# Copying the split Q and K terms straight from SBUF into interleaved score stacks

### Which function is being tuned?

```python
qh = heads(x @ Wq.T + bq); kh = heads(ctx @ Wk.T + bk); vh = heads(ctx @ Wv.T + bv)
attn = where(mask == 0, -1e9, qh @ kh.T / sqrt(8))
x1 = layernorm(merge(softmax(attn) @ vh) @ Wo.T + bo + x) * gamma + beta

q = heads(rmsnorm(x1) @ Wq1.T); kn = rmsnorm(ctx); k, v = heads(kn @ Wk1.T), heads(kn @ Wv1.T)
w = where(abs(pos - idx) <= 1, relu(q @ k.T / sqrt(8)) ** 2, 0)
out = x1 + merge(w / max(sum(w), 1e-6) @ v) @ Wo1.T
```

### What does the change do?

The stack rows are reordered to half, dimension, term: row 64e + 8d + i holds term product i of dimension d in half e. Since the projections' columns lie in the order half, dimension, pair of heads, one term is one transfer of 128 KB from SBUF to the 16 stack rows i, i + 8, and so on; the scratch in DRAM is gone. Rows 6 and 7 of each eight are constants: the stacks are filled once with 0 (qst) and 1 (kst) on DVE, and the mask row and the two maxima rows take their places by transfers. Groups g >= 2 are prepared from step 8g - 16, eight steps later than before. For groups 0 and 1 the residues go to DVE; the padding of V is filled at POOL's start; group 0's mask is loaded straight to 128 partitions.

```diff
-    E_ROWS = 6 * HD
     HALF = 64
-    MASK_ROW = E_ROWS
-    M_ROW = E_ROWS + 1
-    A_ROWS = E_ROWS + 1
-    B_ROWS = E_ROWS + 3
+    MASK_ROW = 6
+    M_ROW = HALF - 2
+    A_ROWS = HALF - 2
+    B_ROWS = HALF
...
     def prep_slot(g):
-        return (-16, -12)[g] if g < 2 else 8 * g - 24
+        return (-16, -12)[g] if g < 2 else 8 * g - 16
...
-        q_scr = [dram(f"q_scr{i}", [3, D, GT], BF16) for i in range(2)]
-        k_scr = [dram(f"k_scr{i}", [3, D, GT], BF16) for i in range(2)]
...
-            def write_q(g, i):
-                if g >= 2 and i == 0:
-                    sp.wait_ge(q_st[(g - 2) % 3], 16 * Q_READS * ((g - 2) // 3 + 1))
-                sp.dma_start(q_scr[g % 2][i], q3[:, i, :]).then_inc(q_wr[i], 16)
-
-            def write_k(g, i):
-                if g >= 2 and i == 0:
-                    sp.wait_ge(k_st[(g - 2) % 3], 16 * K_READS * ((g - 2) // 3 + 1))
-                sp.dma_start(k_scr[g % 2][i], k3[:, i, :]).then_inc(k_wr[i], 16)
-
-            def rows_d(scr, i, n, e):
-                return scr[i:i + n, HALF * e:HALF * (e + 1), :].rearrange("t (d a) n -> t d (a n)", a=T)
-
             def stack_free(g):
                 if g >= 3:
                     sp.wait_ge(b_ps, 8 * (g - 2))
-
-            def read_q(g):
-                stack_free(g)
-                p = g % 3
-                for i, (at, n) in enumerate(((0, 3), (3, 2), (5, 1))):
-                    sp.wait_ge(q_wr[i], 16 * (g + 1))
-                    for e in range(2):
-                        lo = HALF * e + HD * at
-                        sp.dma_start(qst[p][lo:lo + HD * n, :, :].rearrange("p t n -> p (t n)"),
-                                     rows_d(q_scr[g % 2], i, 1, e).to_broadcast([n, HD, T * GT])).then_inc(q_st[p], 16)
-
-            def read_k(g):
-                stack_free(g)
-                p = g % 3
-                for i in range(3):
-                    sp.wait_ge(k_wr[i], 16 * (g + 1))
-                for at, n in ((0, 3), (3, 2), (5, 1)):
-                    for e in range(2):
-                        lo = HALF * e + HD * at
-                        sp.dma_start(kst[p][lo:lo + HD * n, :, :].rearrange("p t n -> p (t n)"),
-                                     rows_d(k_scr[g % 2], 0, n, e)).then_inc(k_st[p], 16)
+                else:
+                    sp.wait_ge(stack_ok, 2 * (g + 1))
+
+            def stack_term(stack, term, rows, landed):
+                for r in rows:
+                    sp.dma_start(stack[r:r + 8 * (2 * HD - 1) + 1:8, :, :], term).then_inc(landed, 16)
+
+            def stack_q(g, i):
+                stack_term(qst[g % 3], q3[:, i, :], ((0, 1, 2), (3, 4), (5,))[i], q_st[g % 3])
+
+            def stack_k(g, i):
+                stack_term(kst[g % 3], k3[:, i, :], ((0, 3, 5), (1, 4), (2,))[i], k_st[g % 3])
+
+            def constant_rows(g):
+                sp.dma_start(qst[g][MASK_ROW:MASK_ROW + HALF + 1:HALF, :, :],
+                             ones[0:2, None, :].to_broadcast([2, T, GT])).then_inc(ones_in[g], 16)
 
             def mask_rows(g):
-                stack_free(g)
-                for e in range(2):
-                    at = HALF * e + MASK_ROW
-                    sp.dma_start(kst[g % 3][at:at + 1, :, :],
-                                 flat_of(mrow_scr, g)[:, None, :].to_broadcast([1, T, GT])).then_inc(k_st[g % 3], 16)
+                sp.dma_start(kst[g % 3][MASK_ROW:MASK_ROW + HALF + 1:HALF, :, :],
+                             flat_of(mrow_scr, g)[:, None, :].to_broadcast([2, T, GT])).then_inc(k_st[g % 3], 16)
 
             def max_rows(j):
                 g, at = j // 2, 2 * S * (j % 2)
                 sp.wait_ge(m_ok, j + 1)
-                for i in range(2):
-                    for e in range(2):
-                        row = HALF * e + M_ROW + i
-                        lo = 2 * T * i + T * e
-                        sp.dma_start(qst[g % 3][row:row + 1, :, at:at + 2 * S], mTs[j % 2][lo:lo + T, :]).then_inc(m_st[j % 2], 16)
-
-            sp.dma_start(mask_ld[:, :], mask).then_inc(mask_in, 16)
+                for e in range(2):
+                    row = HALF * e + M_ROW
+                    sp.dma_start(qst[g % 3][row:row + 2, :, at:at + 2 * S], mTs[j % 2][2 * T * e:2 * T * (e + 1), :]).then_inc(m_st[j % 2], 16)
...
             sp.dma_start(wqk[:, :, :], w_qk).then_inc(wqk_in, 16)
             load_x(0)
             load_c(0)
-            sp.dma_start(idx_ld[:, :], idx).then_inc(idx_ld_in, 16)
+            sp.dma_start(mask0[:, :], flat_of(mask, 0).to_broadcast([P, GT])).then_inc(keep0_in, 16)
+            sp.dma_start(mask_ld[:, :], mask).then_inc(mask_in, 16)
+            sp.wait_ge(ones_ok, 1)
+            stack_free(0)
+            constant_rows(0)
             load_x(1)
             load_c(1)
+            sp.dma_start(idx_ld[:, :], idx).then_inc(idx_ld_in, 16)
             sp.wait_ge(masks_ok, 1)
+            sp.dma_start(mrow_scr, mrow32[:, :]).then_inc(mrow_wr, 16)
             sp.dma_start(keep_scr, keep32[:, :]).then_inc(keep_wr, 16)
-            sp.dma_start(mrow_scr, mrow32[:, :]).then_inc(mrow_wr, 16)
-            sp.wait_ge(keep_wr, 16)
-            load_keep(0)
-            load_keep(1)
 
             def step(n):
                 G, u = n // 8, n % 8
                 for g in range(NG):
                     at = n - prep_slot(g)
-                    if at == 8 and g >= 2:
-                        read_q(g)
-                    if at == 9 and g >= 2:
-                        read_k(g)
+                    if at == 0:
+                        stack_free(g)
+                        sp.wait_ge(q_hi, g + 1)
+                        stack_q(g, 0)
+                    if at == 1:
+                        if g == 0:
+                            sp.wait_ge(mrow_wr, 16)
+                            sp.wait_ge(keep_wr, 16)
+                            load_keep(1)
+                        elif g < 3:
+                            constant_rows(g)
+                        sp.wait_ge(q_mid, g + 1)
+                        stack_q(g, 1)
+                        sp.wait_ge(q_lo, g + 1)
+                        stack_q(g, 2)
                         mask_rows(g)
-                    if at == 0:
-                        sp.wait_ge(q_hi, g + 1)
-                        write_q(g, 0)
-                    if at == 1:
-                        sp.wait_ge(q_mid, g + 1)
-                        write_q(g, 1)
-                        sp.wait_ge(q_lo, g + 1)
-                        write_q(g, 2)
                     if at == 2:
                         sp.wait_ge(k_hi, g + 1)
-                        write_k(g, 0)
+                        stack_k(g, 0)
                     if at == 3:
                         sp.wait_ge(k_mid, g + 1)
-                        write_k(g, 1)
-                        if g < 2:
-                            read_q(g)
+                        stack_k(g, 1)
+                    if at == 4:
                         sp.wait_ge(k_lo, g + 1)
-                        write_k(g, 2)
-                        if g == 0:
-                            sp.wait_ge(mrow_wr, 16)
-                        if g < 2:
-                            mask_rows(g)
-                            read_k(g)
-                if n == -12:
+                        stack_k(g, 2)
...
-                    if n == 8 * g - 31:
+                    if n == 8 * g - 23:
                         load_x(g)
-                    if n == 8 * g - 27:
+                    if n == 8 * g - 19:
                         load_c(g)
                         load_keep(g)
...
+            for i in range(2):
+                alone(pool.memset(vpad[i][:, :, :, :].rearrange("p b h c -> p (b h c)"), 0.0))
+                for e in range(2):
+                    v = vpad[i][:, :, :, :].rearrange("p b (t e) c -> p (b t) e c", e=2)
+                    alone(pool.memset(v[:, :, e, 16 + HD * e:16 + HD * (e + 1)], 1.0))
+            pool.sem_inc(vpad_ok, 1)
...
-                    if at == 1:
+                    if at == 1 and g >= 2:
                         pool.wait_ge(q_mid, g + 1)
-                        need(pool, q_wr[2], 16 * g)
                         pool.tensor_tensor(q3[:, 2, :], rq[:, :], q3[:, 1, :], ALU.subtract).then_inc(q_lo, 1)
-                    if at == 2:
+                    if at == 2 and g >= 2:
                         pool.wait_ge(k_hi, g + 1)
-                        need(pool, k_lo, g)
                         pool.tensor_tensor(kf[:, :], kf[:, :], k3[:, 0, :], ALU.subtract).then_inc(k_r, 1)
-                    if at == 4:
+                    if at == 4 and g >= 2:
                         pool.wait_ge(k_mid, g + 1)
-                        need(pool, k_wr[2], 16 * g)
                         pool.tensor_tensor(k3[:, 2, :], kf[:, :], k3[:, 1, :], ALU.subtract).then_inc(k_lo, 1)
-                if n == -11:
-                    for i in range(2):
-                        alone(pool.memset(vpad[i][:, :, :, :].rearrange("p b h c -> p (b h c)"), 0.0))
```

(81 more changed lines are left out.)

### What does the profiler show before the change?

One profiled execution on the slowest core, in us unless ns is written; L12 is line 12 of the kernel. 1 busy time (PEld: TensorE's weight loads), 2 busy tenths in 40 slices (PEclk: granted clock), 3 DMA queues, 4 the chain that ended last, 5 costly groups with the idle time before them and its releaser, 6 DMA issues.

```text
span 366.4 us, 7707 instructions
## 1 busy us (share of the span) xinstructions
PE 240.7 (66%) x2978; PEld 187.4 (51%) x2978; DVE 190.8 (52%) x316; ACT 156.0 (43%) x308; POOL 149.5 (41%) x227
## 2 busy tenths in 40 slices
PE   4310048209659668787988778698878869883852
PEld 1100015105536545765766667587667758773742
DVE  0110034405244556876777777567747746656461
ACT  0430023106455674584657457445634744621200
POOL 2272002201300652729456462913642390674722
PEclk9665555555687987999999989989969998998796
DMA  4441531432433334335254252222201103010000
GB/s 146 141 125 40 167 100 59 146 131 87 163 95 131 131 127 147 118 120 164 76 184 132 86 176 78 74 69 96 61 15 32 33 2 89 3 30 1 0 29 29
DMA packets 28751, 33.27 MB, mean 91 GB/s; under 512 B 3420, under 2 KB 25004, under 8 KB 27180
## 3 DMA queue, kind: packets, MB, share of 16 engines
q1 hardware_dynamic: 27808, 32.05, 27.4%
q10 hardware_dynamic: 908, 0.74, 0.7%
HBM read 23.96 MB, written 8.41 MB: 88 GB/s over the span
## 4 chain that ended last, share of the span: by engine, by line
POOL 22%; PE 20%; issue 19%; DMA 16%; SPq 11%; DVE 6%; ACTq 3%; ACT 2%; POOLq 1%; DVEq 0%
DMA qst<-mTs 7%; DMA k_scr<-k 6%; PE ps_tok L613 3%; DMA q_scr<-q 3%; SPq L296 3%; POOL o L482 3%; POOL onehot L506 3%; SPq L279 3%; PE ps_s L638 2%; PE ps_l L638 2%; POOL x L495 2%; POOL tg L492 2%; POOL tg L500 2%; PE ps_b L526 2%; DVE prod L919 2%
## 5 line engine op out<-in xcount | busy, mean ns | idle before, releaser
L885 DVE TENSOR_REDUCE negm<-ps_a 128x8 f32<-128x1024 f32 x64 | 78.1, 1221 | 97.4 <-PE ps_a L545 97.4
L768 ACT ACTIVATE probs<-ps_b 128x1024 f32<-128x1024 f32 x64 | 65.3, 1021 | 75.6 <-PE ps_b L526 75.6
L545 PE MATMUL ps_a<-kst,qst 49*128 49x128 bf16 x512 | 28.9, 240 | 30.2 <-DMA kst<-k_scr 27.3
L526 PE MATMUL ps_b<-qst,kst 51*128 51x128 bf16 x512 | 27.3, 230 | 21.0 <-DMA qst<-mTs 19.0
L545 PEld LDWEIGHTS ps_a<-kst,qst 49*128 49x128 bf16 x512 | 19.4, 106 | 35.9 <-issue 28.5
L402 POOL TENSOR_TENSOR q<-rq,q 128x512 bf16<-128x512 f32 x8 | 9.2, 1156 | 68.6 <-ACT q L787 68.6
L613 PE MATMUL ps_tok<-probs,vpad 128*32 128x128 f32 x1024 | 34.4, 291 | 3.3 <-DVE y L972 3.2
L613 PEld LDWEIGHTS ps_tok<-probs,vpad 128*32 128x32 f32 x1024 | 29.8, 118 | 10.0 <-issue 9.2
L638 PE MATMUL ps_l<-kv,onehot 128*128 128x128 f32 x192 | 29.7, 294 | 6.9 <-DVE prod L919 6.1
L526 PEld LDWEIGHTS ps_b<-qst,kst 51*128 51x128 bf16 x512 | 15.5, 98 | 31.7 <-DMA qst<-mTs 20.6
L638 PEld LDWEIGHTS ps_l<-kv,onehot 128*128 128x128 f32 x192 | 25.9, 205 | 9.0 <-DVE prod L919 7.5
(11 more groups left out here) (99 smaller groups left out, 469.2 us busy)
## 6 DMA issues: line engine op xcount, KB each, us to landing
q_scr<-q SPq DMA_DIRECT2D x24, 128.0 KB, 10.8
k_scr<-k SPq DMA_DIRECT2D x24, 128.0 KB, 10.2
qst<-q_scr SPq DMA_DIRECT2D x16, 192.0 KB
kst<-k_scr SPq DMA_DIRECT2D x16, 192.0 KB
xT<-in_xT_dram SPq DMA_DIRECT2D x8, 256.0 KB, 10.6
cT<-in_ctxT_dram SPq DMA_DIRECT2D x8, 256.0 KB, 4.5
qst<-q_scr SPq DMA_DIRECT2D x16, 128.0 KB
kst<-k_scr SPq DMA_DIRECT2D x16, 128.0 KB
```

The costliest lines, as they stand in the source:

```text
L526: last = nc.tensor.matmul(ps_b[:, 512 * e + (t % 4) * P:512 * e + (t % 4 + 1) * P], kst[p][rows, t, at:at + S], qst[p][rows, t, at:at + S] ...
L545: last = nc.tensor.matmul(ps_a[:, 512 * e + (t % 4) * P:512 * e + (t % 4 + 1) * P], qst[p][rows, t, at:at + S], kst[p][rows, t, at:at + S] ...
L768: act.activation(probs[b % 3][:, 1024 * c:1024 * (c + 1)], ps_b[:, :], ACT.Exp, scale=SCALE).then_inc(exp_ok, 1)
L885: nc.vector.tensor_reduce(negm[j % 2][:, b % 2, :, 4 * c:4 * c + 4], ps_a[:, :].rearrange("p (e t k) -> p e t k", e=2, t=4), AX.X, ALU.max ...
```

### How fast was the old version?

| | |
|---|---|
| median of 3 runs | 369.35 us (368.71 to 373.85) |
| the profiled execution | 368.36 us, span 366.4 us |
| mean granted TensorE clock | 0.829 |
| PE, PEld | 240.7 us (66%), 187.4 us (51%) |
| DVE | 190.8 us (52%) |
| ACT | 156.0 us (43%) |
| POOL | 149.5 us (41%) |
| DMA | 28751 packets, 33.27 MB |

### What did the forecast say?

It took the start to bound what the change touches: step 0 comes 31 us earlier, shorter queues give 4 us more, later preparation takes back 2, so 369.35 - 33 = 336 us, range 322 to 352.

### Did it help?

Faster: a run takes 10.3% less time than it did.

| | before | after |
|---|---|---|
| median | 369.03 us (4 runs) | 332.72 us (4 runs, 330.4 to 337.43) |
| ratio, 95% interval | | 0.8967 (0.8866 to 0.9069) |
| profiled execution, span | 368.36 us, 366.4 us | 330.82 us, 328.9 us |
| mean granted TensorE clock | 0.829 | 0.867 |
| DVE busy | 190.8 us (52%) | 210.7 us (64%) |

The higher granted clock is not the cause of the gain: four runs of the kernel before at 0.94 to 0.945, on other chips, took 363.4 to 367.8 us.

What follows compares the result with a forecast made beforehand.

Steps and rivals of the forecast that it cites:

- First scores: First score matmul, at the kernel's start: expected near 27 us, 22 us earlier than 49.34 us.
- step 0: First use of the maxima's rows, after first scores: expected at about 51 us, 31 us earlier.
- shorter queues: Behind step 0, ahead of the next maxima: shorter queues give perhaps 4 us more.
- group 2's later preparation: Group 2 prepared behind step 0, in a later, fuller group: takes back 2 us.
- taking away one of two hops: Stack transfers without the DRAM trip: 28 transfers a group become 17; part of first scores coming 22 us earlier.
- The 5 us for group 0's 13 copies: Before first scores: 13 copies, 1.6 MB, need about 5 us at the queue's busy rate.
- The splits of Q and K: Group 0's start, before first scores: the splits take some 6 us.
- The four stack memsets ahead of group 0: On DVE at the start: 3.6 us each, 14 us at worst; first residue begins between 10 and 18 us.
- group 1's split: Between first scores and step 0: splitting group 1 costs about 4 us before the maxima.
- eight half steps: Between first scores and step 0: eight half steps of 2.5 to 3 us each.
- The slower way: Copies into 16 partitions take 3 us each, 39 us a group against 32: about 390 us; chance of slower 0.05.

### Why was the prediction right, and where its reason was not?

The main cause of the 36 us is the shape of the stack transfers that the new row order allows. The old stack reads, with the term as slowest dimension, kept two or three of the 16 DMA engines busy (a mean busy share of 0.16, 62 GB/s, while a 128 KB write waited 10.8 us behind them). With reads of 16 rows the share was 0.66, 10.6 engines, at 201 GB/s, and the writes between them landed after 1.8 to 2.9 us in the median.

Three measurements show it. With the round trip through DRAM, the old order of the start and the old place of group 2's preparation all put back, but 16-row reads kept, the kernel took 335.2 us, so these three are worth little. Reshaping only the reads of the old kernel, to 8 rows, gave 353.9 us, 12 to 17 us less. Cutting the 16-row reads of the 335.2 us kernel to 8 rows made it 357.2 us; there the loss came through twice as many issues of 0.58 us on SyncE, so this step shows the worth of few, wide transfers, and does not by itself separate engines from issues.

What is not shown is how the rest of the gain divides between 16 rows instead of 8, the issuing of reads term by term, and the maxima rows in two transfers instead of four; the last two were not put back alone. The constants' move off ScalarE's queue won nothing ahead of group 0's first residue: it began at 14.21 us before, and at 14.13 us with the three parts put back and the constants moved.

The Trainium skill, "DMA: Bandwidth & Descriptors", section "Why a DMA increments its semaphore by 16 and not by 1", says that a transfer runs on the largest number up to 16 that divides the slowest non-unit dimension of both its access patterns, on the lowest-numbered engines. By that rule 3 x 8 rows get 3 engines, 2 x 8 rows 2, 8 rows 8 and 16 rows 16; the traces agree as far as a mean share can show it, with 2.6 and 7.4 engines busy on average in stretches that hold mostly reads of the old shapes and of 8 rows, and 10.6 with 16 rows; a mean share does not tell which engines ran.

Point by point:

- The milestones and the time held. First scores were forecast near 27 us and came at 25.6 us; step 0, the first use of the maxima's rows, at 51 us and came at 50.1 us; behind it 2 us net were forecast (4 from shorter queues, less 2 for group 2's later preparation) and 5.2 us were won; 336 us were 332.7 us. In part this was luck, as the next points show.
- The step that failed is the one that gave the gain to taking away one of two hops. With the round trip alone put back the kernel took 331.7 us (ratio 0.8994, against 0.8967 without it, intervals of 0.01 either way); in the trace it cost 3.7 us at step 0. The hop through DRAM was slow mainly because of the reads that stood before it in the queue. The forecast had the symptom in hand, transfers that "wait behind one another in one queue", and did not ask why six reads, 0.8 MB, held the next write for 10.8 us when the same queue's busy rate (32.05 MB in 27.4% of the span) would move them in an estimated 2.5 us.
- The 5 us for group 0's 13 copies, taken from the queue's rate, were mis-sized. The copies are bound by issuing: six took 3.80 us on SyncE, 0.63 us each, and from the first issue at 14.8 us to the first scores at 25.6 us it was 10.8 us. The splits of Q and K were shorter than the 6 us assumed (14.1 to 18.3 us) and ran beside the copies, and so the sum of the two, 11 us, came out at 11.4 us by luck.
- The four stack memsets ahead of group 0 were sized rightly, 14 us at worst against 12.4 us (1.2 to 13.7 us), and held group 0's first residue to 14.13 us, where it had been at 14.21 us before. So up to there the change won nothing. The last two, from 29.8 to 35.8 us between the first two maxima, were not in the sum. Moving four of the six memsets to POOL brought 323.2 us, 9.5 us less. The stretch from first scores to step 0 then took 18.8 us; with the memsets it took 24.5 us, against 24 us forecast without them, the low end of its own terms (4 us for group 1's split and eight half steps of 2.5 to 3 us). So that term was some 5 us too long, and the forgotten memsets made up for it: luck again.
- Moving group 2's preparation was booked as part of the gain and as 2 us lost later. Neither is seen: back at its old place the kernel took 330.2 us (ratio 0.8926, 0.8807 to 0.9046), and from the third group's comparison to the sixth's it is 95.3 us after, 96.4 us before. The V padding and the residues of groups 0 and 1, put back into POOL's old order, made it no slower either (329.5 us).
- The slower way, in which writing into only 16 partitions holds each copy to 3 us one after the other, did not come: a copy lands after 2.4 us in the median, and copies overlap, with an issue every 0.6 us.

```profile
qst<-q SPq DMA_DIRECT2D x48, 128.0 KB, 2.4
```

### What carries over to other kernels?

When transfers of a modest size land late, read the DMA share of that very stretch: here transfers waited at a share of 0.16, so few engines worked, and what helped was a slowest dimension of 16 rows, not fewer bytes or fewer hops. Then count what each transfer costs its issuing queue: here the next limit was the number of issues, 0.6 us each. Before crediting a change of many parts to its most visible one, put that part back alone: here it was worth next to nothing, and a part that looked like bookkeeping, the row order, carried the gain.

### What did the runs show of the hardware that was not expected?

- SyncE's issue of a read from DRAM into 16 stack rows, every eighth partition, took 0.58 us (3 in 1.74 us), and into 8 such rows, with half the bytes, 0.58 us too (6 in 3.49 us), but into 8 neighbouring rows 0.33 us (12 in 4.01 us, in the old kernel with 8-row reads).
- A memset of a 128 x 4096 bfloat16 tile took 1.76 us with zeros and 3.47 us with ones: the first is recorded as 2048 words of four bytes. The Trainium skill, "VectorE: DVE Perf Modes", section "Zero memsets can be issued as uint32 (trn2)", describes this form for zeros; the trace agrees, at half the time.
